# Attention on one core: row maxima split before they are turned, output projections issued one place later

## The chip, the cores and the metric

The kernel runs on one core of a Trainium2 chip. The time is the device time of one execution in microseconds (us); the median of three runs is compared. Engines are named as in the profile: PE (TensorE, matmul), PEld (its weight loads), DVE (VectorE), ACT (ScalarE), POOL (GpSimd), SP (SyncE, which issues the DMAs here).

## The reference

Sixteen batches of 1024 tokens of width 256, in float32. Cut to what matters:

```
xn = layernorm(x)
q, k, v = xn @ Wq, xn @ Wk, xn @ Wv              # 16 heads of 16, 4 groups of keys and values
scores = einsum('bqhd,bkhd->bhqk', q, k) * 0.25
s = (softmax(scores) @ v) @ Wo
g = silu(ffn(xn))                                # silu(gate) * up, weights int / 127
out = x + s * g
```

## The kernel before

The first part (`project`, up to about 740 us) makes q, k, v as float16 parts and the gate. The change leaves it alone. The second part (`attend`) runs 16 batches one behind the other. A batch has 8 half-steps (4 groups of heads by 2 halves of the queries), a half-step has 8 slots (`kt`, 128 keys each), so a batch has 64 slots `s`, and `kt = s % 8`.

In each slot each engine works through its own list, written out by hand; semaphores are all that ties them:

- PE makes four score products for this half-step (`scores`, L937: float16, 50 rows, 512 queries; on half of the array's rows) and, between them, two pairs of products for the maxima of the half-step after next (`maxima.max_scores`, L123). After the second score stands the first half of the weighted values of two slots ago (`late_values(..., 0)`, L950: float32, 32 columns of the array each, four head positions side by side), after the fourth score the second half (`late_values(..., 1)`). PE's list of a slot is thus score, maxima pair, score, values, and the same again.
- ACT takes the exponential of each score bank (L1044). Scores, turned maxima and projections share three PSUM banks in turn (`S_BANKS`, `use % S_BANKS`), each free again when ACT has read it. At `kt == 1` ACT also copies the finished output sums of the half-step before (`copy_outputs`, L1019): it waits until the last weighted values of that half-step are done, and the first values of the new half-step (PE, slot `kt == 2`) wait for the copy, since both use bank `O_BANK`.
- DVE reduces each maxima pair, 1024 scores per row, to `minus_max` (L152), two per slot, from a ring of two bank pairs.
- Once per half-step, in slot `kt == 3`, the 16 columns of `minus_max` are turned into rows: PE transposes them in float32 (`turn_max`, L960), ACT scales and copies the 16 x 128 result (L1028), POOL splits it into a float16 high and low part (L1107, L1109), and SP sends it with four DMAs into two extra rows of `q_stack` (`send_max`, L884), where the scores of the next half-step need it at `kt == 0`. There are 127 such turns here.
- In batches 1 to 15, eight slots (`PROJECT`: s = 9, 13, 17, 21, 25, 29, 33, 41) also hold the output projection of a 128-token tile of the batch before (`project`, L971, six products 128 x 128 x 256). Five of them have `kt == 1`, three `kt == 5`. On PE it stands between the fourth score and the second half of the values. ACT reads it (L1035), POOL gates and adds (L1128, L1130).

Of the kernel before, what the change touches and what calls it, by code (L numbers as in the profile page):

```python
# [26 lines left out]
P = 128  # L27
# [713 lines left out]
def attend(nc, psum, ident, maxima, x, wo_half, y_scale, gate_in, outputs, inverses, out, batches):  # L741
# [28 lines left out]


    TURN_KT = 3
    PROJECT = {s: (n // QT, n % QT) for n, s in enumerate((9, 13, 17, 21, 25, 29, 33, 41))}

    def has_maxima(b, hs):
# [22 lines left out]
    with ExitStack() as ctx:  # L798
# [13 lines left out]
        x_b = sb("x_b", [P, KT, dim])  # L812
        gate_b = sb("gate_b", [P, KT, dim])
        y_b = sb("y_b", [P, KT, dim])
        max_turned = sb("max_turned", [UNITS, HALVES, P])

        o_scaled = sem("o_scaled")
        o_high = sem("o_high")
# [2 lines left out]
        s_read = sem("s_read")  # L821
        max_split = sem("max_split")
        high_split = sem("high_split")
        gated = sem("gated")
        av_done = sem("av_done")
        o_copied = sem("o_copied")
# [16 lines left out]
        @block.sync  # L843
        def _(sp):
            sp.sem_inc(stored, stored0)
            for half in range(HALVES):
                sp.sem_inc(o_sent[half], o_sent0)

            def send_outputs(b, hs):

                g, half = hs // HALVES, hs % HALVES
                sp.wait_ge(o_copied, HALF_STEPS * b + hs + 1 + copied0)
                sp.dma_start(o_rows[b, half, g], o_sum[:, half]).then_inc(o_sent[half], 16)

            def gather_outputs(b, half):

                sp.wait_ge(o_sent[half], 16 * GROUPS * (b + 1) + o_sent0)
                sp.wait_ge(norm_done, HALVES * b + half + 1 - HALVES + norm0)
                sp.dma_start(sum_b[:, half], o_heads[b, half, :, HEAD_DIM].rearrange("h (q n) -> h q n", n=SUMS)
                             ).then_inc(sum_in, 16)  # L860
                for k in range(2):
                    heads = slice(k * HEADS // 2, (k + 1) * HEADS // 2)
                    sp.dma_start(o_b[:, half, k], o_heads[b, half, heads, 0:HEAD_DIM]).then_inc(o_in[half], 16)

            def spread_inverses(b, half):

                sp.wait_ge(inv_done, HALVES * b + half + 1)
                sp.dma_start(inverse_rows[b, half], inv_b[:, half]).then_inc(inv_sent, 16)
                sp.wait_ge(inv_sent, 16 * (HALVES * b + half + 1))
                for k in range(2):  # L870
                    heads = slice(k * HEADS // 2, (k + 1) * HEADS // 2)
                    sp.dma_start(inv_wide[:, half, k],
                                 inverses[b, half, heads].unsqueeze(1).to_broadcast([HEADS // 2, HEAD_DIM, BANK])
                                 ).then_inc(inv_in[half], 16)

            def send_max(b, hs):

                step = HALF_STEPS * b + hs + 1
                g, half = step // HALVES % GROUPS, step % HALVES
                sp.wait_ge(max_split, HALF_STEPS * b + hs + 1)  # L880
                for tile in range(2):
                    for a in range(MAX_ROWS):
                        row = tile * maxima.TILE + STACK + a
                        sp.dma_start(maxima.q_stack[row:row + 1, g, half, 2 * tile:2 * tile + 2].rearrange("p j n -> p (j n)"),  # L884
                                     maxima.max_parts[tile * 2 * QT:(tile + 1) * 2 * QT, half, a]
                                     ).then_inc(maxima.max_in[half], 16)

            for b in range(batches):
                for g in range(GROUPS):
                    for half in range(HALVES):  # L890
                        hs = HALVES * g + half
                        if hs:
                            send_outputs(b, hs - 1)
                        elif b:
                            send_outputs(b - 1, HALF_STEPS - 1)
                        if hs == 1 and b:
                            spread_inverses(b - 1, 1)
                        if hs == HALF_STEPS - 1:
                            gather_outputs(b, 0)
                        if turns_maxima(b, KT * hs + TURN_KT):  # L900
                            send_max(b, hs)
                        if hs == HALF_STEPS - 1:
                            spread_inverses(b, 0)
                        if hs == 0 and b:
                            gather_outputs(b - 1, 1)
                        if half == 0 and not (b == batches - 1 and g > 0):

                            sp.wait_ge(av_done, 2 * (SLOTS * b + HALVES * KT * g) + av0)
                            maxima.load_step(sp, b + (g > 0), (g + GROUPS - 1) % GROUPS)
                        if hs == HALF_STEPS // 2 + 1:  # L910

                            if b:
                                sp.wait_ge(summed, KT * b)
                                sp.dma_start(out_v[b - 1], y_b[:]).then_inc(stored, 16)
                            sp.dma_start(x_b[:], x_v[b]).then_inc(residual_in, 16)
                            sp.dma_start(gate_b[:], gate_v[b]).then_inc(residual_in, 16)
            send_outputs(batches - 1, HALF_STEPS - 1)
            gather_outputs(batches - 1, 1)
            spread_inverses(batches - 1, 1)
            for hq in range(2):  # L920
                sp.wait_ge(summed, KT * (batches - 1) + QT * (hq + 1))
                tiles = slice(hq * QT, (hq + 1) * QT)
                sp.dma_start(out_v[batches - 1][:, tiles], y_b[:, tiles]).then_inc(stored, 16)
            sp.wait_ge(stored, 16 * (batches + 1) + stored0)

        @block.tensor
        def _(pe):
# [27 lines left out]
            def turn_max(b, s):  # L955

                step, use = HALF_STEPS * b + s // KT + 1, S_USE[b, s, "turn"]
                pe.wait_ge(s_read, use + 1 - S_BANKS + read0)
                pe.wait_ge(maxima.ring_free, max_use(0, KT * (step - HALVES + 1), 0) + maxima.RING0)
                pe.transpose(psum[0:UNITS, use % S_BANKS, 0:P], maxima.minus_max[:, step % HALVES],  # L960
                             ident[:]).then_inc(s_filled, 1)

            def project(b, hq, t, use):

# [14 lines left out]
                    weighted_values(b - 1, s - LAG + SLOTS, part)  # L979

            pe.wait_ge(maxima.ones_done, 2)
            for b in range(batches):
                for s in range(SLOTS):
                    hs, kt = s // KT, s % KT
# [12 lines left out]
                            late_values(b, s, 0)  # L997
                    if turns_maxima(b, s):
                        turn_max(b, s)
                    if b and s in PROJECT:  # L1000
                        project(b - 1, *PROJECT[s], S_USE[b, s, "project"])
                    late_values(b, s, 1)
            for s in range(SLOTS - LAG, SLOTS):
                for part in range(2):
                    weighted_values(batches - 1, s, part)
# [4 lines left out]
        def _(act):  # L1010
# [10 lines left out]
            def read_maxima(b, s):  # L1021

                step, use = HALF_STEPS * b + s // KT + 1, S_USE[b, s, "turn"]
                half, turned = step % HALVES, psum[0:UNITS, use % S_BANKS, 0:P]
                act.wait_ge(s_filled, use + 1)
                if HALF_STEPS * b + s // KT:
                    act.wait_ge(max_split, HALF_STEPS * b + s // KT)
                nc.scalar.activation(max_turned[:, half], turned, ACT.Copy, scale=1.0 / maxima.MAX_UNIT).then_inc(s_read, 1)  # L1028

            def read_projection(b, tile, use):  # L1030

# [29 lines left out]
        def _(dve):  # L1061
# [16 lines left out]
            for b in range(batches):  # L1078
                for s in range(SLOTS):
                    hs, kt = s // KT, s % KT  # L1080
                    n_half = HALF_STEPS * b + hs
                    if kt == 0 and has_maxima(b, hs) and n_half:
                        dve.wait_ge(s_filled, S_USE[(n_half - 1) // HALF_STEPS, (n_half - 1) % HALF_STEPS * KT + TURN_KT, "turn"] + 1)
                    if has_maxima(b, hs):
                        for j in range(2):
                            unit = 2 * kt + j
# [10 lines left out]
        @block.gpsimd  # L1097
        def _(pool):
            pool.sem_inc(norm_done, norm0)

            def split_maxima(b, s):

                step, use = HALF_STEPS * b + s // KT + 1, S_USE[b, s, "turn"]
                half = step % HALVES
                pool.wait_ge(s_read, use + 1 + read0)
                pool.wait_ge(maxima.max_in[half], 2 * MAX_ROWS * 16 * (step // HALVES) + maxima.MAX_IN0)
                nc.gpsimd.tensor_copy(maxima.max_parts[:, half, 0], max_turned[:, half]).then_inc(high_split, 1)  # L1107
                pool.wait_ge(high_split, HALF_STEPS * b + s // KT + 1)
                nc.gpsimd.tensor_tensor(maxima.max_parts[:, half, 1], max_turned[:, half], maxima.max_parts[:, half, 0],  # L1109
                                        ALU.subtract).then_inc(max_split, 1)  # L1110

            def normalise(b, half):
# [18 lines left out]

            for b in range(batches):
                for s in range(SLOTS):
                    if turns_maxima(b, s):
                        split_maxima(b, s)
                    if b and s == 3:
                        normalise(b - 1, 0)
# [59 lines left out]
```

## Time and profile before

| | us |
|---|---|
| median of 3 runs (3223.94 to 3224.78) | 3224.35 |
| profiled execution, its own time | 3225.51 |
| its span, first to last instruction | 3223.7 |
| busy in the span: PE / DVE / ACT / POOL | 3108.9 / 2786.4 / 2596.8 / 788.0 |
| mean granted clock of PE, share of full | 0.989 |

Busy time of PE counts the drain of pipelined matmuls, so it reads near 100% even where PE could issue more. Of more use are the starts of neighbouring instructions on one engine, and the idle time put down to another engine in square brackets at the end of a row.

### The profile page before, as it was taken

What the parts mean: (1) busy time and instruction counts of PE and PEld (TensorE: products, weight loads), DVE (VectorE), ACT (ScalarE), POOL (GpSimd) and SP (SyncE); (2) the same over time, 40 slices, a digit from 0 to 9 for tenths busy, and PEclk for the clock granted to TensorE, in tenths of its full rate; (3) what the DMA queues carried; (4) which work ended last, traced back from release to release, by engine and by line L of the source; (5) the groups of instructions that cost most, each with busy time, mean ns of one, the idle gap of its engine ahead of it and who ended that gap; (6) DMA issues with size and microseconds to landing.
All of it is one profiled execution on the core that took longest, in us unless ns stands there. A gap on an engine that the chain in (4) does not pass through costs nothing.

```text
span 3223.7 us, 76199 instructions
## 1 busy us (share of the span) xinstructions
PE 3108.9 (96%) x30021; PEld 1083.4 (34%) x30021; DVE 2786.4 (86%) x3021; ACT 2596.8 (81%) x5025; POOL 788.0 (24%) x961
## 2 busy tenths in 40 slices
PE   6999999988999999999999999999999999999997
PEld 3666666642222222222222222222222222222222
DVE  6555556569999999999999999999999999999992
ACT  2444444436999999999999999999999999999996
POOL 3555555530020202121212122121212020202121
PEclk9999999998999999999999999999999999999998
DMA  2233322231232232323241423232223323232312
GB/s 94 88 91 91 91 81 87 88 95 32 76 66 88 61 97 55 94 57 105 54 105 47 108 59 91 82 69 85 74 86 69 87 62 94 56 97 55 103 33 94
DMA packets 323495, 253.66 MB, mean 79 GB/s; under 512 B 126848, under 2 KB 283776, under 8 KB 323200
## 3 DMA queue, kind: packets, MB, share of 16 engines
q1 hardware_dynamic: 323200, 249.56, 28.7%
q8 instruction: 206, 3.38, 0.4%
q14 instruction: 89, 0.73, 0.1%
HBM read 155.06 MB, written 93.32 MB: 77 GB/s over the span
## 4 chain that ended last, share of the span: by engine, by line
PE 68%; ACT 6%; issue 1%; DMA 1%; SPq 1%; DVE 0%; POOL 0%; ACTq 0%; POOLq 0%; DVEq 0%
PE psum L950 34%; PE psum L937 19%; PE psum L123 12%; ACT probs L1044 4%; PE psum L971 3%; ACT o_sum L1019 2%; PE psum L960 1%; DMA inverses<-inv_b 0%; DMA inv_wide<-inverses 0%; SPq L101 0%; SPq L884 0%; DMA q_stack<-max_parts 0%; POOL y_b L1128 0%; SPq L103 0%; DVE minus_max L152 0%
## 5 line engine op out<-in xcount | busy, mean ns | idle before, releaser
L152 DVE TENSOR_REDUCE minus_max<-psum 128x1 f32<-128x1024 f32 x2048 | 2352.8, 1214 | 92.9 <-PE psum L123 80.5
L1044 ACT ACTIVATE probs<-psum 128x512 f32<-128x512 f32 x4096 | 2184.4, 597 | 142.3 <-PE psum L937 81.9
L950 PE MATMUL psum<-probs,v_ones 128*32 128x256 f32 x16384 | 1309.2, 391 | 40.8 <-ACT o_sum L1019 40.8
L937 PE MATMUL psum<-q_stack,k_stack 50*128 50x512 f16 x4096 | 1249.9, 383 | 3.6 <-ACTq L1011 2.3
L123 PE MATMUL psum<-k_stack,q_stack 48*128 48x512 f16 x4096 | 1224.6, 385 | 15.7 <-DVE minus_max L152 14.5
L950 PEld LDWEIGHTS psum<-probs,v_ones 128*32 128x32 f32 x16384 | 326.4, 108 | 802.0 <-issue 413.7
L937 PEld LDWEIGHTS psum<-q_stack,k_stack 50*128 50x128 f16 x4096 | 260.4, 93 | 875.0 <-ACT probs L1044 758.3
L1107 POOL CAST max_parts<-max_turned 16x128 f16<-16x128 f32 x127 | 35.6, 280 | 1156.3 <-ACT max_turned L1028 1156.3
L472 DVE SCALAR_TENSOR_TENSOR h_t<-psum,silu_gate 128x512 f32<-128x512 f32 x192 | 132.8, 692 | 204.8 <-ACT silu_gate L712 204.8
L601 PE MATMUL psum<-xn_high,w_half 128*128 128x512 f16 x768 | 292.5, 381 | 12.4 <-issue 12.4
L601 PE MATMUL psum<-xn_low,w_half 128*128 128x512 f16 x768 | 292.2, 380 | 0.0
L1128 POOL TENSOR_TENSOR y_b<-y_b,gate_b 128x256 f32<-128x256 f32 x128 | 93.2, 728 | 803.8 <-ACT y_b L1035 803.8
L526 POOL TENSOR_TENSOR h_low<-h_t,h_high 128x512 f16<-128x512 f32 x192 | 221.9, 1156 | 241.4 <-DVE h_high L475 241.4
L712 ACT ACTIVATE silu_gate<-psum 128x512 f32<-128x512 f32 x192 | 114.6, 597 | 201.7 <-PE psum L601 199.9
L123 PEld LDWEIGHTS psum<-k_stack,q_stack 48*128 48x128 f16 x4096 | 218.6, 94 | 32.4 <-DVE minus_max L152 27.4
L601 PE MATMUL psum<-w_half,h_high 128*128 128x256 f16 x768 | 172.8, 274 | 1.3 <-POOL h_low L526 1.3
L601 PE MATMUL psum<-w_half,h_low 128*128 128x256 f16 x768 | 172.5, 274 | 0.0
L729 ACT ACTIVATE gate_t<-psum 128x512 f32<-128x512 f32 x64 | 38.2, 597 | 144.8 <-PE psum L601 144.8
L971 PE MATMUL psum<-wo_half,o_half 128*128 128x256 f16 x768 | 108.0, 279 | 14.3 <-DVE o_half L1076 14.0
L601 PEld LDWEIGHTS psum<-xn_high,w_half 128*128 128x128 f16 x768 | 75.3, 98 | 106.3 <-DVE h_t L472 17.1
L475 DVE CAST h_high<-h_t 128x512 f16<-128x512 f32 x192 | 105.0, 547 | 6.5
L1019 ACT COPY o_sum<-psum 128x512 f32<-128x512 f32 x128 | 75.4, 589 | 38.7 <-PE psum L950 38.7
(103 smaller groups left out, 1572.2 us busy)
## 6 DMA issues: line engine op xcount, KB each, us to landing
q_stack<-q_parts SPq DMA_DIRECT2D x768, 64.0 KB, 2.6
outputs<-o_sum SPq DMA_DIRECT2D x128, 256.0 KB, 2.1
x_t<-x SPq DMA_DIRECT2D x32, 512.0 KB, 4.2
q_parts<-parts SPq DMA_DIRECT2D x64, 256.0 KB, 2.3
gate_rows<-gate_t SPq DMA_DIRECT2D x32, 512.0 KB, 3.2
x_b<-x SPq DMA_DIRECT2D x16, 1024.0 KB, 8.3
gate_b<-gate_rows SPq DMA_DIRECT2D x16, 1024.0 KB, 11.3
o_b<-outputs SPq DMA_DIRECT2D x64, 256.0 KB
```

Of the source, the lines that this page charges most:

```text
L123: ins = pe.matmul(self.psum[:, self.ring_bank(at) + tile], self.q_stack[rows, g, half, j, queries], self.k_stack[rows, g, tile * BANK:(til ...
L152: self.nc.vector.tensor_reduce(self.minus_max[:, half, unit:unit + 1], self.psum[:, bank:bank + 2].rearrange("p a n -> p (a n)"), AX.X, AL ...
L472: nc.vector.scalar_tensor_tensor(h_t[:, m], psum[:, 5 + 2 * (m % 2)], H_SCALE / XN_SCALE, silu_gate[:, m % 2], ALU.mult, ALU.mult).then_in ...
L475: nc.vector.tensor_copy(h_high[:, m], h_t[:, m]).then_inc(h_high_done, 1)
L526: nc.gpsimd.tensor_tensor(h_low[:, m], h_t[:, m], h_high[:, m], ALU.subtract).then_inc(h_low_done, 1)
L601: ins = pe.matmul(out, lhs, rhs, start=(n == 0), stop=(n == len(products) - 1))
L712: nc.scalar.activation(silu_gate[:, m % 2], psum[:, 4 + 2 * (m % 2)], ACT.Silu, scale=WEIGHT_SCALE / XN_SCALE).then_inc(silu_done, 1)
L937: pe.matmul(psum[:, use % S_BANKS], maxima.k_stack[rows, g, kt * P:(kt + 1) * P], maxima.q_stack[rows, g, half, HEAD_AT[j]], start=True, s ...
L950: ins = pe.matmul(psum[32 * j:32 * j + 32, O_BANK, queries], maxima.v_ones[:, g, kt], probs[:, kt % NR, HEAD_AT[j], queries], start=(kt == ...
L971: ins = pe.matmul(psum[:, use % S_BANKS, 0:dim], lhs, rhs, start=(n == 0), stop=(n == len(products) - 1))
L1019: nc.scalar.copy(o_sum[:, half], psum[:, O_BANK]).then_inc(o_copied, 1)
L1044: nc.scalar.activation(probs[:, kt % NR, j], psum[:, use % S_BANKS], ACT.Exp, scale=SCORE_SCALE).then_inc(s_read, 1)
```

## The change

The maxima are split before they are turned. In slot `kt == 1` POOL scales `minus_max` (128 x 16), casts it to float16 and subtracts, three instructions on 128 partitions, into `max_half`. In slot `kt == 3` PE turns both parts with one float16 product of 32 columns against a float16 identity; ACT copies the 32 x 128 result as float16 into `max_rows`, from where SP sends the rows as soon as ACT has read them. PE's turn now waits for the split, DVE's first reduction of a half-step for the split instead of the turn. POOL makes two constants ahead of the first batch. On PE the projection of a `PROJECT` slot moves behind the second half of the values.

```
--- before.py
+++ after.py
@@ -772,0 +773 @@
+    SPLIT_KT = 1
@@ -815 +816,5 @@
-        max_turned = sb("max_turned", [UNITS, HALVES, P])
+        max_unit = sb("max_unit", [P, UNITS])
+        max_scaled = sb("max_scaled", [P, UNITS])
+        max_half = sb("max_half", [P, HALVES, MAX_ROWS, UNITS], F16)
+        max_rows = sb("max_rows", [MAX_ROWS * UNITS, HALVES, P], F16)
+        ident_half = sb("ident_half", [P, P], F16)
@@ -823,0 +829,2 @@
+        max_is_scaled = sem("max_is_scaled")
+        turn_consts = sem("turn_consts")
@@ -880 +887 @@
-                sp.wait_ge(max_split, HALF_STEPS * b + hs + 1)
+                sp.wait_ge(s_read, S_USE[b, KT * hs + TURN_KT, "turn"] + 1 + read0)
@@ -883 +890 @@
-                        row = tile * maxima.TILE + STACK + a
+                        row, unit = tile * maxima.TILE + STACK + a, a * UNITS + tile * 2 * QT
@@ -885,2 +892 @@
-                                     maxima.max_parts[tile * 2 * QT:(tile + 1) * 2 * QT, half, a]
-                                     ).then_inc(maxima.max_in[half], 16)
+                                     max_rows[unit:unit + 2 * QT, half]).then_inc(maxima.max_in[half], 16)
@@ -959,3 +965,3 @@
-                pe.wait_ge(maxima.ring_free, max_use(0, KT * (step - HALVES + 1), 0) + maxima.RING0)
-                pe.transpose(psum[0:UNITS, use % S_BANKS, 0:P], maxima.minus_max[:, step % HALVES],
-                             ident[:]).then_inc(s_filled, 1)
+                pe.wait_ge(max_split, step)
+                pe.matmul(psum[0:MAX_ROWS * UNITS, use % S_BANKS, 0:P], max_half[:, step % HALVES].rearrange("p a u -> p (a u)"),
+                          ident_half[:], start=True, stop=True).then_inc(s_filled, 1)
@@ -981,0 +988 @@
+            pe.wait_ge(turn_consts, 2)
@@ -999,0 +1007 @@
+                    late_values(b, s, 1)
@@ -1002 +1009,0 @@
-                    late_values(b, s, 1)
@@ -1024 +1031 @@
-                half, turned = step % HALVES, psum[0:UNITS, use % S_BANKS, 0:P]
+                half = step % HALVES
@@ -1026,3 +1033,2 @@
-                if HALF_STEPS * b + s // KT:
-                    act.wait_ge(max_split, HALF_STEPS * b + s // KT)
-                nc.scalar.activation(max_turned[:, half], turned, ACT.Copy, scale=1.0 / maxima.MAX_UNIT).then_inc(s_read, 1)
+                act.wait_ge(maxima.max_in[half], 2 * MAX_ROWS * 16 * (step // HALVES) + maxima.MAX_IN0)
+                nc.scalar.copy(max_rows[:, half], psum[0:MAX_ROWS * UNITS, use % S_BANKS, 0:P]).then_inc(s_read, 1)
@@ -1083 +1089 @@
-                        dve.wait_ge(s_filled, S_USE[(n_half - 1) // HALF_STEPS, (n_half - 1) % HALF_STEPS * KT + TURN_KT, "turn"] + 1)
+                        dve.wait_ge(max_split, n_half)
@@ -1099,0 +1106,3 @@
+            nc.gpsimd.memset(max_unit[:], 1.0 / maxima.MAX_UNIT).then_inc(turn_consts, 1)
+            nc.gpsimd.tensor_copy(ident_half[:], ident[:]).then_inc(turn_consts, 1)
+            pool.wait_ge(turn_consts, 2)
@@ -1103 +1112 @@
-                step, use = HALF_STEPS * b + s // KT + 1, S_USE[b, s, "turn"]
+                step = HALF_STEPS * b + s // KT + 1
@@ -1105,5 +1114,9 @@
-                pool.wait_ge(s_read, use + 1 + read0)
-                pool.wait_ge(maxima.max_in[half], 2 * MAX_ROWS * 16 * (step // HALVES) + maxima.MAX_IN0)
-                nc.gpsimd.tensor_copy(maxima.max_parts[:, half, 0], max_turned[:, half]).then_inc(high_split, 1)
-                pool.wait_ge(high_split, HALF_STEPS * b + s // KT + 1)
-                nc.gpsimd.tensor_tensor(maxima.max_parts[:, half, 1], max_turned[:, half], maxima.max_parts[:, half, 0],
+                pool.wait_ge(maxima.ring_free, max_use(0, KT * (step - HALVES + 1), 0) + maxima.RING0)
+                if step > HALVES:
+                    before = step - HALVES - 1
+                    pool.wait_ge(s_filled, S_USE[before // HALF_STEPS, before % HALF_STEPS * KT + TURN_KT, "turn"] + 1)
+                nc.gpsimd.tensor_tensor(max_scaled[:], maxima.minus_max[:, half], max_unit[:], ALU.mult).then_inc(max_is_scaled, 1)
+                pool.wait_ge(max_is_scaled, step)
+                nc.gpsimd.tensor_copy(max_half[:, half, 0], max_scaled[:]).then_inc(high_split, 1)
+                pool.wait_ge(high_split, step)
+                nc.gpsimd.tensor_tensor(max_half[:, half, 1], max_scaled[:], max_half[:, half, 0],
@@ -1134 +1147 @@
-                    if turns_maxima(b, s):
+                    if turns_maxima(b, s + TURN_KT - SPLIT_KT):
```

PE's list in slot s = 9 of batch 1 (`kt == 1`, with a projection), from the third score of the slot to the first values of the next. Before:

```order
L937 MATMUL psum<-q_stack,k_stack 128x512
L123 MATMUL psum<-k_stack,q_stack 128x512 x2
L937 MATMUL psum<-q_stack,k_stack 128x512
L971 MATMUL psum<-wo_half,o_half 128x256 x6
L950 MATMUL psum<-probs,v_ones 32x256 x4
L937 MATMUL psum<-q_stack,k_stack 128x512
L123 MATMUL psum<-k_stack,q_stack 128x512 x2
L937 MATMUL psum<-q_stack,k_stack 128x512
L950 MATMUL psum<-probs,v_ones 32x256 x4
```

The same place in the changed kernel (its lines are numbered a little higher: L943 scores, L956 values, L977 projection):

```order
L943 MATMUL psum<-q_stack,k_stack 128x512
L123 MATMUL psum<-k_stack,q_stack 128x512 x2
L943 MATMUL psum<-q_stack,k_stack 128x512
L956 MATMUL psum<-probs,v_ones 32x256 x4
L977 MATMUL psum<-wo_half,o_half 128x256 x6
L943 MATMUL psum<-q_stack,k_stack 128x512
L123 MATMUL psum<-k_stack,q_stack 128x512 x2
L943 MATMUL psum<-q_stack,k_stack 128x512
L956 MATMUL psum<-probs,v_ones 32x256 x4
```

The projection and the second half of the values have changed places; nothing else moved.

POOL's list in batch 1 from the slot s = 9 to s = 19, before (L1128 and L1130 gate and add a tile, L1117 to L1121 normalise a half of the outputs):

```order
L1128 TENSOR_TENSOR y_b<-y_b,gate_b 128x256
L1130 TENSOR_TENSOR y_b<-y_b,x_b 128x256
L1107 CAST max_parts<-max_turned 16x128
L1109 TENSOR_TENSOR max_parts<-max_turned,max_parts 16x128
L1117 TENSOR_TENSOR o_b<-o_b,inv_wide 128x1024
L1119 CAST o_half<-o_b 128x1024
L1121 TENSOR_TENSOR o_half<-o_b,o_half 128x1024
L1128 TENSOR_TENSOR y_b<-y_b,gate_b 128x256
L1130 TENSOR_TENSOR y_b<-y_b,x_b 128x256
L1128 TENSOR_TENSOR y_b<-y_b,gate_b 128x256
L1130 TENSOR_TENSOR y_b<-y_b,x_b 128x256
L1107 CAST max_parts<-max_turned 16x128
```

And in the changed kernel:

```order
L1118 TENSOR_TENSOR max_scaled<-minus_max,max_unit 128x16
L1120 CAST max_half<-max_scaled 128x16
L1122 TENSOR_TENSOR max_half<-max_scaled,max_half 128x16
L1141 TENSOR_TENSOR y_b<-y_b,gate_b 128x256
L1143 TENSOR_TENSOR y_b<-y_b,x_b 128x256
L1130 TENSOR_TENSOR o_b<-o_b,inv_wide 128x1024
L1132 CAST o_half<-o_b 128x1024
L1134 TENSOR_TENSOR o_half<-o_b,o_half 128x1024
L1141 TENSOR_TENSOR y_b<-y_b,gate_b 128x256
L1143 TENSOR_TENSOR y_b<-y_b,x_b 128x256
L1118 TENSOR_TENSOR max_scaled<-minus_max,max_unit 128x16
L1120 CAST max_half<-max_scaled 128x16
```

The split now stands ahead of the gating of slots 9 and 17, and the tightest place is that of s = 17: it comes behind a normalisation and the gating of slot 13, and PE's turn in s = 19 waits for it.

## Rows read from the trace of the kernel before

**Rows 1.** The page: PE's busy time; chain by engine; one steady stretch.

```profile
PE 3108.9 (96%) x30021; PEld 1083.4 (34%) x30021; DVE 2786.4 (86%) x3021; ACT 2596.8 (81%) x5025; POOL 788.0 (24%) x961
...
PE 68%; ACT 6%; issue 1%; DMA 1%; SPq 1%; DVE 0%; POOL 0%; ACTq 0%; POOLq 0%; DVEq 0%
...
1400.00:1700.00 300.00, 295.18 (x3120) 81.06 (x3118) 289.40 (x255) 282.05 (x549) 51.82 (x73) 1.00 0.30 80
```

**Rows 2.** Turns on PE: all (durations ns), then four starts in the timeline.

```profile
L960 PE MATMUL psum<-ident,minus_max x127: 277/277/278, 755.1 to 3166.8; 128*16 128x128 f32 x127
...
1575.62 0.28 PE L960 MATMUL psum<-ident,minus_max 128*16 128x128 f32 x1
...
1595.44 0.28 PE L960 MATMUL psum<-ident,minus_max 128*16 128x128 f32 x1
...
1614.51 0.28 PE L960 MATMUL psum<-ident,minus_max 128*16 128x128 f32 x1
...
1632.97 0.28 PE L960 MATMUL psum<-ident,minus_max 128*16 128x128 f32 x1
```

**Rows 3.** Timeline of a plain stretch: PE, six periods apart; DVE, ten reductions, a reciprocal.

```profile
1500.10 0.39 PE L937 MATMUL psum<-q_stack,k_stack 50*128 50x512 f16 x1
...
1506.75 0.39 PE L937 MATMUL psum<-q_stack,k_stack 50*128 50x512 f16 x1
...
1518.32 11.40 DVE L152 TENSOR_REDUCE minus_max<-psum 128x1 f32<-128x1024 f32 x10
1529.64 0.54 DVE L1065 RECIPROCAL inv_b<-sum_b 128x64 f32<-128x64 f32 x1
```

**Rows 4.** Timeline at kt == 1 without a projection, PE then ACT.

```profile
1511.69 0.38 PE L937 MATMUL psum<-q_stack,k_stack 50*128 50x512 f16 x1
1512.00 0.64 PE L950 MATMUL psum<-probs,v_ones 128*32 128x256 f32 x8
...
1512.82 0.38 PE L937 MATMUL psum<-q_stack,k_stack 50*128 50x512 f16 x1
1513.57 0.42 PE L950 MATMUL psum<-probs,v_ones 128*32 128x256 f32 x4 [0.37 <-ACT o_sum L1019]
...
1512.83 0.59 ACT L1019 COPY o_sum<-psum 128x512 f32<-128x512 f32 x1
```

**Rows 5.** The same with a projection, PE then ACT.

```profile
1589.61 0.38 PE L937 MATMUL psum<-q_stack,k_stack 50*128 50x512 f16 x1
1589.92 0.83 PE L971 MATMUL psum<-wo_half,o_half 128*128 128x256 f16 x6
...
1590.68 0.64 PE L950 MATMUL psum<-probs,v_ones 128*32 128x256 f32 x8
1591.25 0.39 PE L937 MATMUL psum<-q_stack,k_stack 50*128 50x512 f16 x1
...
1591.48 0.38 PE L937 MATMUL psum<-q_stack,k_stack 50*128 50x512 f16 x1
1592.12 0.64 PE L950 MATMUL psum<-probs,v_ones 128*32 128x256 f32 x8 [0.26 <-ACT o_sum L1019]
...
1591.39 0.58 ACT L1019 COPY o_sum<-psum 128x512 f32<-128x512 f32 x1 [0.50 <-PE psum L950]
```

**Rows 6.** PE timeline: values behind a turn; float32 transposes of the first part.

```profile
1575.83 0.64 PE L950 MATMUL psum<-probs,v_ones 128*32 128x256 f32 x8
...
49.59 1.04 PE L560 MATMUL psum<-ident,xn 128*128 128x128 f32 x8
50.46 0.38 PE L601 MATMUL psum<-xn_high,w_half 128*128 128x512 f16 x1
```

**Rows 7.** POOL: its costs (group row, timeline); DVE beside it.

```profile
L1109 POOL TENSOR_TENSOR max_parts<-max_turned,max_parts 16x128 f16<-16x128 f32 x127 | 53.1, 418 | 10.2
...
1547.88 2.14 POOL L1121 TENSOR_TENSOR o_half<-o_b,o_half 128x1024 f16<-128x1024 f32 x1
...
1550.78 0.73 POOL L1130 TENSOR_TENSOR y_b<-y_b,x_b 128x256 f32<-128x256 f32 x1
...
1543.75 6.87 DVE L152 TENSOR_REDUCE minus_max<-psum 128x1 f32<-128x1024 f32 x6
```

## Prediction before the run

> **What bounds the kernel now.** I read the page first. PE is busy 96% of the span, DVE 86%, and the chain that ended last is 68% PE [rows 1]. Busy time alone doesn't decide it: in a steady 300 us PE, DVE and ACT all read between 282 and 295 us [rows 1], and a matmul's row holds its drain. So I went to the timeline and took starts instead. The first kernel part is untouched by the change, so only the second counts; there the half-step, from one turn of the maxima to the next, is the unit. 127 turns lie between 755.1 and 3166.8 us [rows 2], 19.14 us apart on average. They come in three lengths: 1614.51 to 1632.97, 18.46 us, with no projection between them; 1595.44 to 1614.51, 19.07 us, with one (kt = 1); 1575.62 to 1595.44, 19.82 us, with two (kt = 5 and kt = 1) [rows 2].
>
> These lengths can be built from PE alone. PE's period (score, maxima pair, score, half a slot's values) is (1506.75 - 1500.10) / 6 = 1.108 us [rows 3], and a half-step has 16 of them, 17.73 us. DVE needs (11.40 - 1.21) / 9 = 1.132 us for each reduction, 1.21 us being the last one's own length [rows 3]; 16 of them are 18.11 us. So in the plain stretches DVE is the slower by 0.024 us a period and PE runs ahead, but only as far as the ring's two bank pairs allow; whatever PE does beside its periods eats this lead, and then DVE waits for PE. What PE does beside them:
> - The turn: the values behind it start 1575.83 - 1575.62 = 0.21 us later [rows 2, 6].
> - A projection: 1590.68 - 1589.92 = 0.76 us [rows 5].
> - The wait for ACT's copy of the output sums at kt = 1. Without a projection, PE's values start 1513.57 - 1512.82 = 0.75 us behind the last score, where a score is otherwise followed by values after 0.31 us (1511.69 to 1512.00): 0.44 us lost [rows 4]. With a projection it is 1592.12 - 1591.48 = 0.64, so 0.33 us lost [rows 5].
>
> The sums are 17.73 + 0.21 + 0.44 = 18.38, 17.73 + 0.21 + 0.76 + 0.33 = 19.03, and with another projection 19.79, against 18.46, 19.07 and 19.82 measured. PE's list with its waits explains the time to 0.08 us in a half-step. The kernel is bound by PE, with DVE 0.3 us behind it in a half-step without a projection.
>
> **Part 1, projections behind the values.** PE's own work stays the same: six products, eight value instructions. What moves is the moment at which the last values of the old half-step are done. Before, at kt = 1 with a projection, PE's order is score (1589.61), projection (1589.92), values (1590.68, 0.64 us long), and only then can ACT copy, at 1591.39, after 0.50 us of idle time put down to those values [rows 5]. PE has meanwhile issued the next slot's first scores and stands at 1591.48 + 0.31 with nothing to do until 1592.12. With the values ahead of the projection ACT can copy as it does without one: the copy starts 1512.83 - 1511.69 = 1.14 us after the slot's fourth score, since ACT is then the late one (exponentials), and PE's next values may start at 1513.57 - 1511.69 = 1.88 us [rows 4]. PE comes to them later than that: 0.31 to the values, 0.57 for them (1590.68 to 1591.25), 0.76 for the projection, 0.23 and 0.31 for the next scores [rows 5], which is 2.18 us. The wait is gone, with 0.30 us to spare. The old order takes 1592.12 - 1589.61 = 2.51, so 0.33 us are gained, in five slots of each of 15 batches: 75 x 0.33 = 24.7 us. The three projections at kt = 5 have no copy, their values merely change places with them: 0. ACT then reads the projection behind its copy; the projection is done about 0.31 + 0.57 + 0.76 + 0.1 = 1.74 us after the fourth score, the copy ends at 1.14 + 0.59 = 1.73, so ACT loses nothing, and the next score's exponential was not ready before that either. If this cover went, ACT has slack (exponentials are 0.60 us in their rows but 282 of 300 us busy leaves 18).
>
> What is not in the trace is the pair "values, then projection, then score". The nearest gaps are those around it now: before and behind a projection PE changes how its array is divided and the gap is about 0.1 us longer than the product's own time (last projection product to values, values to score). The old order has three such changes (score, projection, values, score) and so has the new. I take no difference; the bound is one more or one fewer change, 0.1 us in 120 projections, plus or minus 12 us.
>
> **Part 2, the turn on PE.** The old turn takes 0.21 us. Float32 transposes on the whole array at full clock, eight from 49.59 to 50.46, take 0.109 us each [rows 6]; the turn has the same 128 columns, so some 0.10 us of it is not the product. The new one is float16, one pass in place of two: half of 0.109, some 0.055 us. Whether the 0.10 us stays with it, the trace does not show: the new product uses 32 columns of the array, as the values behind it do. So it costs between 0.055 and 0.15 us. I take 0.08, near the lower end, because the row it is nearest to in shape is that of the values themselves, which follow each other on these columns without such a gap. Gain: 127 x (0.21 - 0.08) = 16 us, bounds 127 x 0.06 = 7 and 127 x 0.15 = 19.
>
> The Trainium skill bears on this in "TensorEngine Tiling (Array Packing)", Tiling Modes, Key Properties: a change of tiling mode drains TensorE, and under Restrictions a float32 transpose cannot be column-tiled. By that rule the old turn had to leave the mode of the values and pay the drain, which agrees with 0.21 against 0.109 above, and the new one need not: the sum would then sit at its 0.055 end, 3 us better than mine.
>
> **Part 3, the split on POOL.** Three instructions on 128 x 16 take the place of two on 16 x 128. Their nearest rows: 0.42 us (16 x 128), 0.73 us (128 x 256), 2.14 us (128 x 1024) [rows 7]. For 16 elements I take 0.2 to 0.4 each, with hand-overs about 1 us in all. They may start when DVE has finished the former half-step, some 1.5 us into slot 0, and PE asks for them in slot 3, over 6 us in: cover about 4 us. The tightest place is s = 17, where POOL gates a tile until 1550.78 + 0.73 = 1551.5 [rows 7] and the turn stands at about 1555.8 (1575.62 less 19.82): 4.3 us, less the 0.5 us by which PE now comes earlier. Behind PE's wait would stand all its scores. Cost: 0. ACT's read keeps its size; SP's four DMAs start earlier, since POOL no longer stands between, and the rows they write are needed five slots later: 0. DVE's first reduction of a half-step waits for a split made a half-step ago: 0. DVE's six reductions beside POOL's largest work take (6.87 - 1.21) / 5 = 1.132 us each [rows 7], no more than elsewhere, so POOL's new work doesn't slow it: 0.
>
> **Does DVE let PE have it?** A half-step without projection falls to 18.46 - 0.13 = 18.33, above DVE's 18.11; with one, 19.07 - 0.46 = 18.61. Only the 16 half-steps where a reciprocal adds about 0.46 us to DVE (1529.64, the next reduction may follow after 0.46 of its 0.54 us) [rows 3] can give some back, say 0.06 us each: 1 us.
>
> **Sum.** 24.7 + 16 - 1 = 39.7 us from the profiled execution's 3225.5: 3185.8. The median of the runs stands 1.2 us under it, so 3184.7; I say 3185. A measurement of this kernel tells about 0.2%, 6.4 us, from no change.
>
> **Rivals.**
> - The gap stays at the turn: it gives 7 us instead of 16, 3194. For it: the trace shows this 0.10 us wherever the kind of product changes, and this may be tied to the kind, not the columns.
> - The new order of projection and values costs one more change of the array, 12 us: 3197. For it: no row shows this order. Against: the count of changes is equal. With the former rival together 3206.
> - The copy is not what held PE; the wait moves to another wait on ACT, which must read the projection between copy and exponential. Then only the turn pays: 3224.4 - 16 + 1 = 3209. Against: ACT's order and instants worked out above, with 0.30 us to spare.
> - The other side: PE's turn waits for POOL. Let the three instructions with hand-overs take c. At 15 turns the cover is 3.8 us, at the other 112 some 4 to 5.6 (middle 5). The 39.7 us and 6.4 more are spent when 15(c - 3.8) + 112(c - 5) = 46, c = 5.2 us. At c = 6.4, three times the 128 x 1024 row, it would be 15 x 2.6 + 112 x 1.4 = 196 us lost: 3381. From 5.2 us it decides; rows of larger shape make 3 x 0.73 = 2.2 us, so it is nearly excluded.
> - No change within 0.2%: both savings would have to be taken back by DVE, which has 0.35 us per half-step left. Against it: the sum of PE's parts above.
>
> **Numbers.** Likeliest 0.62 (3179 to 3190), gap stays 0.17, one more change 0.10, copy doesn't matter 0.05, no change 0.03, slower 0.03. The first two and the nearer half of the third reach from 3178 to 3198. Faster 0.94, same 0.03, slower 0.03.
>
> **What would show it.** In the changed trace: ACT's copy at kt = 1 with a projection starts about 1.14 us behind the slot's fourth score, and its idle time, now 0.50 us each, is gone; PE's first values of the next slot stand 0.31 us behind the last score, not 0.64. Values stand some 0.08 us behind the turn; 0.15 would be the first rival. Half-steps measure about 18.33, 18.61 and 19.37 us. POOL's three instructions end long before the turn. I am wrong if PE waits for POOL, if projection to score is longer than 0.2 us, or if DVE's reductions become longer while POOL works.

## The result and the profile after

| | before | changed |
|---|---|---|
| median, us (4 runs each) | 3224.57 | 3198.16 (3197.20 to 3199.28) |
| profiled execution, its span | 3225.51, 3223.7 | 3199.28, 3197.5 |

The ratio is 0.9919 with a 95% interval of 0.9905 to 0.9932: 26 us faster, where 39.7 were forecast, and 0.16 us outside the range. The first term of the forecast (the moved projection) arrived in full, the second (the shorter turn) not at all.

PE's timeline of the changed kernel at kt = 1 with a projection, and ACT's copy there, are the answer to [rows 5]:

```profile
1524.07 0.38 PE L943 MATMUL psum<-q_stack,k_stack 50*128 50x512 f16 x1
1524.38 0.64 PE L956 MATMUL psum<-probs,v_ones 128*32 128x256 f32 x8
1524.95 0.83 PE L977 MATMUL psum<-wo_half,o_half 128*128 128x256 f16 x6
1525.71 0.39 PE L943 MATMUL psum<-q_stack,k_stack 50*128 50x512 f16 x1
...
1525.94 0.38 PE L943 MATMUL psum<-q_stack,k_stack 50*128 50x512 f16 x1
1526.25 0.64 PE L956 MATMUL psum<-probs,v_ones 128*32 128x256 f32 x8
...
1525.23 0.59 ACT L1026 COPY o_sum<-psum 128x512 f32<-128x512 f32 x1
```

ACT's copy starts 1525.23 - 1524.07 = 1.16 us behind the fourth score (1.14 forecast), with no idle time in brackets, and PE's next values stand 0.31 us behind the last score, where it was 0.64. From fourth score to values it is 2.18 us, as forecast, where it was 2.51.

Now the turn. PE, its load of weights for the last score shown, then ACT, in the changed kernel:

```profile
1510.53 0.38 PE L943 MATMUL psum<-q_stack,k_stack 50*128 50x512 f16 x1
1510.84 0.23 PE L966 MATMUL psum<-ident_half,max_half 128*32 128x128 f16 x1
1510.85 0.65 PE L956 MATMUL psum<-probs,v_ones 128*32 128x256 f32 x8
1511.43 0.39 PE L943 MATMUL psum<-q_stack,k_stack 50*128 50x512 f16 x1
...
1511.86 0.39 PE L943 MATMUL psum<-q_stack,k_stack 50*128 50x512 f16 x1
...
1511.86 0.09 PEld L943 LDWEIGHTS psum<-q_stack,k_stack 50*128 50x128 f16 x1 [0.32 <-ACT probs L1050]
...
1509.67 2.13 ACT L1050 ACTIVATE probs<-psum 128x512 f32<-128x512 f32 x4
1511.69 0.24 ACT L1034 CAST max_rows<-psum 32x128 f16<-32x128 f32 x1
```

And the same place in the kernel before (behind the turn of [rows 2] at 1575.62):

```profile
1575.31 0.38 PE L937 MATMUL psum<-q_stack,k_stack 50*128 50x512 f16 x1
...
1576.40 0.39 PE L937 MATMUL psum<-q_stack,k_stack 50*128 50x512 f16 x1
...
1576.64 0.39 PE L937 MATMUL psum<-q_stack,k_stack 50*128 50x512 f16 x1
...
1574.45 2.13 ACT L1044 ACTIVATE probs<-psum 128x512 f32<-128x512 f32 x4
```

The values stand 0.01 us behind the turn, so it costs PE almost nothing. But the second score of the next slot is where it was: 1511.86 - 1510.53 = 1.33 us behind the fourth score, before 1576.64 - 1575.31 = 1.33. (Without a turn it is 1.11.) Between the first and the second score of that slot there are now 0.43 us, before 0.24, where a plain slot has 0.23. What ends just before this score in both is ACT's fourth exponential: 1509.67 + 2.13 = 1511.80, and 1574.45 + 2.13 = 1576.58. That is the bank. Scores, turns and projections share three banks in turn; behind a turn the second score needs the bank of the slot's fourth score, in a plain slot that of the third.

The fourth exponential ends 1.27 us behind the start of the fourth score in both kernels, and the second score follows it by 0.06 us. So between these two scores PE has 1.33 - 1.11 = 0.22 us to spare behind a turn, and the old turn's 0.21 us lay wholly inside. No row of PE's products has this wait in brackets, before or after, since PE's earlier work is still draining meanwhile. The load of that score's weights shows it now, 0.32 us put down to ACT; such a bracket alone proves little, as the load of the first score of a slot has one of 0.41 us in plain slots too. The distance from start to start is what tells.

Starts of turns show the half-steps, answering to [rows 2]:

```profile
1416.96 0.23 PE L966 MATMUL psum<-ident_half,max_half 128*32 128x128 f16 x1
...
1436.46 0.23 PE L966 MATMUL psum<-ident_half,max_half 128*32 128x128 f16 x1
...
1455.20 0.23 PE L966 MATMUL psum<-ident_half,max_half 128*32 128x128 f16 x1
...
1473.66 0.23 PE L966 MATMUL psum<-ident_half,max_half 128*32 128x128 f16 x1
```

A half-step with two projections takes 19.50 us, one with one 18.74, one without 18.46, as before. Each with a projection lost 0.33 us, the others nothing. All three lie 0.13 us above the forecast 19.37, 18.61 and 18.33, which is just the gain that the turn was to bring.

POOL's three instructions are short, and their idle time is put down to DVE:

```profile
L1118 POOL TENSOR_TENSOR max_scaled<-minus_max,max_unit 128x16 f32<-128x16 f32 x127 | 28.1, 221 | 1226.7 <-DVE minus_max L152 1226.6
...
L1122 POOL TENSOR_TENSOR max_half<-max_scaled,max_half 128x16 f16<-128x16 f32 x127 | 27.7, 218 | 10.1
L1120 POOL CAST max_half<-max_scaled 128x16 f16<-128x16 f32 x127 | 25.0, 197 | 8.1
```

At the tight place, s = 17, the three end at 1545.58 us and PE's turn stands at 1549.07, 3.5 us later (3.2 to 4.8 in the batches 1 to 14).

### The profile page after: what moved, and what is told of

Read it like the earlier page. It is cut to its first block, busy times and chain, and to the rows that moved or that the text cites. A ratio compares the mean times of both kernels' runs of the same rounds, so it can differ in the third digit from the quotient of the medians.

```text
span 3197.5 us, 76328 instructions
## 1 busy us (share of the span) xinstructions
PE 3105.1 (97%) x30021; PEld 1063.5 (33%) x30021; DVE 2779.6 (87%) x3021; ACT 2601.6 (81%) x5025; POOL 780.8 (24%) x1090
## 4 chain that ended last, share of the span: by engine, by line
PE 69%; ACT 6%; issue 1%; DMA 0%; DVE 0%; POOL 0%; ACTq 0%; POOLq 0%; SPq 0%; DVEq 0%
PE psum L956 33%; PE psum L943 20%; PE psum L123 12%; ACT probs L1050 5%; PE psum L977 3%; ACT o_sum L1026 1%; PE psum L966 1%; DMA inv_wide<-inverses 0%; DMA inverses<-inv_b 0%; POOL y_b L1141 0%; DVE minus_max L152 0%; DMA sum_b<-outputs 0%; POOL y_b L1143 0%; DMA outputs<-o_sum 0%; ACTq L1049 0%
## 5 line engine op out<-in xcount | busy, mean ns | idle before, releaser
L956 PE MATMUL psum<-probs,v_ones 128*32 128x256 f32 x16384 | 1310.7, 391 | 21.4 <-ACT o_sum L1026 21.4
L943 PE MATMUL psum<-q_stack,k_stack 50*128 50x512 f16 x4096 | 1267.7, 383 | 2.4 <-POOL ident_half L1107 2.4
L956 PEld LDWEIGHTS psum<-probs,v_ones 128*32 128x32 f32 x16384 | 325.8, 108 | 805.8 <-issue 429.0
L943 PEld LDWEIGHTS psum<-q_stack,k_stack 50*128 50x128 f16 x4096 | 251.9, 93 | 865.9 <-ACT probs L1050 780.4
L1118 POOL TENSOR_TENSOR max_scaled<-minus_max,max_unit 128x16 f32<-128x16 f32 x127 | 28.1, 221 | 1226.7 <-DVE minus_max L152 1226.6
L977 PE MATMUL psum<-wo_half,o_half 128*128 128x256 f16 x768 | 108.3, 280 | 13.2 <-DVE o_half L1082 13.2
L1130 POOL TENSOR_TENSOR o_b<-o_b,inv_wide 128x1024 f32<-128x1024 f32 x30 | 70.9, 2362 | 196.9 <-DMA inv_wide<-inverses 196.9
```

The costliest lines, as they stand in the source:

```text
L943: pe.matmul(psum[:, use % S_BANKS], maxima.k_stack[rows, g, kt * P:(kt + 1) * P], maxima.q_stack[rows, g, half, HEAD_AT[j]], start=True, s ...
L956: ins = pe.matmul(psum[32 * j:32 * j + 32, O_BANK, queries], maxima.v_ones[:, g, kt], probs[:, kt % NR, HEAD_AT[j], queries], start=(kt == ...
L977: ins = pe.matmul(psum[:, use % S_BANKS, 0:dim], lhs, rhs, start=(n == 0), stop=(n == len(products) - 1))
```

## The experiments

Two theories stood after the result. R, the ring of banks: the turn's gain is lost in the wait above, wherever the turn stands in a slot that has no other slack. D: the gain is real on PE but DVE takes it back. All runs were compared with the kernel before, whose median was 3224.5 to 3224.8 us each time.

| kernel | median us | ratio to before, 95% interval |
|---|---|---|
| projection moved only | 3199.14 | 0.9922, 0.9909 to 0.9936 |
| maxima split only | 3223.99 | 0.9998, 0.9989 to 1.0007 |
| turn at kt = 1 | 3177.22 | 0.9854, 0.9839 to 0.9869 |
| turn at kt = 2 | 3198.36 | 0.9920, 0.9906 to 0.9933 |
| old turn at kt = 1 | 3189.33 | 0.9890, 0.9874 to 0.9906 |
| turn of 64 columns | 3198.60 | 0.9918, 0.9904 to 0.9933 |
| projections at kt = 1 | 3276.01 | 1.0159, 1.0145 to 1.0174 |
| the same, normalisation behind the split | 3216.94 | 0.9970, 0.9958 to 0.9982 |
| the same, residual in halves | 3167.40 | 0.9824, 0.9810 to 0.9837 |

**Each half of the change alone.** The kernel before with

```
-                    if b and s in PROJECT:
-                        project(b - 1, *PROJECT[s], S_USE[b, s, "project"])
                     late_values(b, s, 1)
+                    if b and s in PROJECT:
+                        project(b - 1, *PROJECT[s], S_USE[b, s, "project"])
```

> The kernel before with one edit: the projection behind the second half of the values; maxima turned and split as before. Theory R (ring): the shorter turn gained nothing, because after a turn PE's second score of the next slot waits for ACT to have read the slot's fourth score (three banks, one taken by the turn), so this alone gives all of the change: 3198 (half-steps of 18.46, 18.74 and 19.50 us). Theory D (DVE takes the turn's gain back only when the half-step is already shorter): a part of the turn's gain is real beside the projections, so this is slower than the full change by some 5 to 15 us, 3203 to 3213.

and the changed kernel with the opposite edit:

> The changed kernel with the projection put back ahead of the values; maxima split by GpSimd and turned by one half-precision product. Theory R: no gain at all, 3224 within 2 us, though values stand 0.01 us behind the turn; the second score of the next slot then stands about 0.43 us behind the first instead of 0.25. Theory D: with projection slots as slow as before DVE has its old slack and a part of 0.2 us x 127 comes through, 3200 to 3215.

Measured 3199.1 and 3224.0. The moved projection is the whole change, the split is worth 0 within 0.1%. Theory D fell with both: it had 3203 to 3213 for the first and 3200 to 3215 for the second, where even with projection slots as slow as before nothing came through. As R has it, the second score of the second kernel stands 0.43 us behind the first (1344.36 and 1344.79 in its timeline).

**The turn in another slot.** `TURN_KT = 3` becomes 1, or 2.

> The changed kernel with the turn in slot kt = 1 instead of kt = 3. There PE waits for ACT's copy of the output sums anyway (0.44 us without a projection), and with a projection the next scores come 0.76 us later, so the bank that the turn takes is no longer missed. Theory R: half-steps fall by 0.2 us, to about 18.25, 18.55 and 19.30, 25 us in all; but at one turn in each of 15 batches (s = 17) GpSimd ends its split some 1 us after PE wants it, which costs up to 15 us: 3173 to 3188. Theory D (DVE is the bound of the half-step at 18.46): nothing is gained, 3198 or slower.

> Control: the changed kernel with the turn in slot kt = 2, where PE waits for nothing else. Theory R: the second score behind the turn waits as at kt = 3, 3198 within 2 us. If merely an earlier place in the half-step helps (theory D with its lead), this lies between kt = 3 and kt = 1, near 3190.

At kt = 1 3177.2, 21 us under the change; at kt = 2 nothing. Two turns with a plain half-step between them at kt = 1:

```profile
1311.37 0.23 PE L966 MATMUL psum<-ident_half,max_half 128*32 128x128 f16 x1
...
1329.60 0.23 PE L966 MATMUL psum<-ident_half,max_half 128*32 128x128 f16 x1
```

18.23 us, so DVE did not bound the 18.46. With projections they are 18.58 and 19.35. The wait for the bank is still there at kt = 1. These are PE in that kernel, from the fourth score on, and ACT's copy:

```profile
1329.29 0.38 PE L943 MATMUL psum<-q_stack,k_stack 50*128 50x512 f16 x1
1329.60 0.23 PE L966 MATMUL psum<-ident_half,max_half 128*32 128x128 f16 x1
...
1330.63 0.39 PE L943 MATMUL psum<-q_stack,k_stack 50*128 50x512 f16 x1
1331.19 0.64 PE L956 MATMUL psum<-probs,v_ones 128*32 128x256 f32 x8 [0.18 <-ACT max_rows L1034]
...
1330.46 0.59 ACT L1026 COPY o_sum<-psum 128x512 f32<-128x512 f32 x1
```

The second score is 1.34 us behind the fourth here as well, but the values behind it had to wait for ACT's copy anyway: they start 1.90 us behind the fourth score, against 1.88 in [rows 4] without a turn, and 0.14 us behind the copy's end, against 0.15. (The bracket names ACT's read of the turn, which ended last; in the program these values wait for the copy.) One wait covers the other, and the slot kt = 3 has lost its own. One expectation missed: GpSimd was never late for slot 17 here, its split ended 0.3 to 2.2 us ahead of the turn.

**What the new product is worth once the turn stands at kt = 1.** The kernel before with the projection moved and `TURN_KT = 1`, its float32 transpose kept.

> The kernel before (float32 transpose, split behind it) with the projection behind the values and the turn in slot kt = 1. By theory R the bank is not missed there either, so half-steps without a projection reach the same 18.23 us as with the new turn; in those with one the transpose's 0.2 us comes in full, since no wait for the copy is left to hide it: 18.75 and 19.5. About 52 half-steps gain 0.2 us against the changed kernel: 3188. If the split by GpSimd is what counts wherever the turn stands, it is 3198; if the shorter turn is worth nothing at all, 3177.

3189.3. From the moved projection alone (3199.1) to the turn at kt = 1 (3177.2) are 22 us: the place alone brings 10, the new product 12 more, where the prediction had 16. So a gain of PE's time was there, but only to be had at another place. The total came as expected, the parts less exactly: half-steps are 18.28 us without a projection (turns at 1312.73 and 1331.01; 18.23 expected), 18.71 and 19.47 with one and two, so against the new product the old one costs 0.05 to 0.13 us of a half-step, nowhere its full 0.20.

**Why the values start 0.01 us behind the turn.** The changed kernel again, `TURN_KT = 3`; the left operand gets 32 more columns, zeros:

```
-        max_half = sb("max_half", [P, HALVES, MAX_ROWS, UNITS], F16)
+        max_half = sb("max_half", [P, HALVES, 2 * MAX_ROWS, UNITS], F16)
-                pe.matmul(psum[0:MAX_ROWS * UNITS, use % S_BANKS, 0:P]
+                pe.matmul(psum[0:2 * MAX_ROWS * UNITS, use % S_BANKS, 0:P]
```

> The changed kernel with a turn of 64 columns (32 of zeros beside the 32 of the maxima), so that its product divides the array another way than the values behind it. If the division of the array is what let the values start 0.01 us behind the turn, they now start some 0.15 us behind it (half of a 0.109 us product and the 0.1 us of a change). If it is the kind of number (half precision), they stay at 0.01 to 0.06. By theory R the time is 3198 in either case, since PE waits 0.2 us for ACT in that slot anyway.

PE's timeline of that kernel around a turn:

```profile
1339.37 0.38 PE L943 MATMUL psum<-q_stack,k_stack 50*128 50x512 f16 x1
1339.68 0.24 PE L966 MATMUL psum<-ident_half,max_half 128*64 128x128 f16 x1
1339.85 0.64 PE L956 MATMUL psum<-probs,v_ones 128*32 128x256 f32 x8
...
1340.70 0.39 PE L943 MATMUL psum<-q_stack,k_stack 50*128 50x512 f16 x1
```

0.17 us with 64 columns, 0.01 with 32, both half precision: it is not the kind of number. The wider product changes the division of the array and also takes a second quarter of it; which of the two costs the 0.16 us, this run does not separate. And PE's 0.16 us more in each turn left the time at 3198.6; the second score is again 1340.70 - 1339.37 = 1.33 us behind the fourth. This shows the slack of that slot from the other side.

**Using it further.** Seven of the eight projections at kt = 1, on top of the turn there (`PROJECT` slots 9, 13, 17, 25, 33, 41, 49, 57; the store and the residual's loads move to the last half-step).

> The turn at kt = 1 and also seven of the eight projections of a batch at kt = 1 (slots 9, 17, 25, 33, 41, 49, 57), one at slot 13; store and residual loads move from the sixth to the last half-step. A projection at kt = 5 costs 0.76 us, one at kt = 1 0.35 (18.58 against 18.23). Two of three move: 2 x 0.41 x 15 = 12 us under the turn-at-kt1 kernel's 3177, 3165. If the transfers moved to the batch's end collide with the next batch's, 3177 or more.

3276, slower than before, and it begins with a moved transfer. The waits of that kernel from 900 to 3100 us (total, times, longest), and its SP rows for the maxima of the second half-step of a batch:

```profile
PE psum L966 <- POOL max_half L1122: 30.3, 13, 3.5
...
PEld psum L943 <- DMA q_stack<-max_rows: 35.4, 16, 3.2
...
PE psum L943 <- DMA q_stack<-max_rows: 27.8, 14, 2.7
...
1544.81 0.58 SPq L860 DMA_DIRECT2D outputs<-o_sum  x1
1545.44 0.42 SPq L875 DMA_DIRECT2D inverses<-inv_b  x1
1550.84 1.22 SPq L879 DMA_DIRECT2D inv_wide<-inverses  x2
1552.10 3.07 SPq L891 DMA_DIRECT2D q_stack<-max_rows  x4
```

The same rows in the kernel with only the turn at kt = 1:

```profile
1218.04 0.43 SPq L875 DMA_DIRECT2D inverses<-inv_b  x1
1219.92 1.22 SPq L879 DMA_DIRECT2D inv_wide<-inverses  x2
1221.18 2.74 SPq L891 DMA_DIRECT2D q_stack<-max_rows  x4
```

From `inverses` to the transfer that waits for it are 5.4 us, there 1.9, and the rows of maxima leave 12.2 us behind their turn (1539.90), there 5.0 (1216.17). The bulk at the batch's end makes the small transfers behind it late; the normalisation waits for them, the split of slot 17 stands behind it in GpSimd's list, and PE's turn waits for the split. That is the prediction's rival "PE's turn waits for POOL", brought on by a late transfer and not by the price of the instructions. The scores of the next half-step wait for the late rows as well.

These waits are only a part of the loss. Behind them PE's granted clock fell from 1.00 to 0.50 (2.4 to 1.2 GHz) for 3 to 10 us in each batch. PE's rows around one fall, then the stretch itself:

```profile
1554.81 0.64 PE L956 MATMUL psum<-probs,v_ones 128*32 128x256 f32 x8
1558.01 0.55 PE L943 MATMUL psum<-q_stack,k_stack 50*128 50x512 f16 x1 [2.56 <-DMA q_stack<-max_rows]
...
1558.92 1.08 PE L956 MATMUL psum<-probs,v_ones 128*32 128x256 f32 x8
...
1560.89 0.92 PE L956 MATMUL psum<-probs,v_ones 128*32 128x256 f32 x8
...
1558.10:1561.50 3.40, 3.40 (x24) 0.55 (x22) 1.73 (x2) 2.02 (x4) 3.26 (x3) 0.50 0.01 2
```

From values to values PE takes 1560.89 - 1558.92 = 1.97 us there, 1.11 at the full clock. The clock stands at 0.50 for 99 us in all between 760 and 3100 us, for 41 us in the next kernel, and for none in the other kernels here. An estimate from these numbers: 99 x (1 - 1.11 / 1.97) = 43 us, so up to 43 of the 109 us between this kernel and the last one below would be the clock's and the rest the waits'.

> The kernel with seven projections at kt = 1, and GpSimd's normalisation of the second half behind the split of slot 17, no longer ahead of it. If the 5 us that each batch lost there were GpSimd's queue alone (PE's turn waited for the split behind the normalisation), this gives 3165 to 3180. If the queue of transfers is late as well (the rows of maxima left it 15 us after their turn), the next scores wait for those rows instead and it stays above 3200.

> As the one before, with the store and the loads of the residual split in two halves, the first in the sixth half-step as in the kernel before, the second in the last. If the bulk of 3 MB at the batch's end is what made the transfer queue late, this reaches 3165 (half-steps of 18.2 and 18.6, one of 19.35); if any bulk there does it, 3175 to 3200.

With the normalisation behind the split 3216.9, 59 us less: no turn waits for POOL any more, and less time passes at the low clock (by the same estimate 18 us of it are left). But the rows of maxima still came late, as its waits show:

```profile
PE psum L943 <- DMA q_stack<-max_rows: 29.2, 15, 4.2
```

With store and loads in two halves this wait is gone too and it is 3167.4, 57 us under the kernel before, 31 under the changed one, and 10 under the kernel with the turn alone at kt = 1 (12 expected for the moved projections); the fastest here. Whether it is the smaller bulk or its earlier place that counts, this run does not separate.

## Why the prediction was wrong, by its steps

- **What bounds the kernel.** PE's list with its waits: right in sum. But the list had a wait that I took for work. I gave the turn 0.21 us because the values follow it after 0.21, and left 0.03 to 0.08 us per half-step over; 0.01 to 0.02 of that was the visible tip of the wait for ACT (0.24 instead of 0.23 us between the two scores behind a turn).
- **Part 1, 24.7 us.** Right, with its place, size and count: 0.33 us in 75 slots, and 0 in the 45 at kt = 5. A half-step with one projection fell from 19.07 to 18.74 us, with two from 19.82 to 19.50. The moved projection alone measures 25.4 us.
- **Part 2, 16 us (bounds 7 and 19).** This step failed: the split and the new product alone brought 0.5 us, nothing clear of noise. PE's price of the new turn was, if anything, too high (0.08 us taken, 0.01 measured). The error is that I took the turn's time for time of the kernel. I asked whether DVE would let PE have it, and did not ask ACT: the bank order that the turn shifts by one makes a later score wait for ACT's fourth exponential, whatever PE saves between them, up to 0.22 us. Neither bound reached down to 0, since I did not rule this out but overlooked it. The sum without this term, 3225.5 - 24.7 = 3200.8, less 1.2, is 3199.6; measured 3198.2.
- **The rule of the Trainium skill** from "TensorEngine Tiling (Array Packing)", Tiling Modes, Key Properties, that a change of tiling mode drains TensorE. The traces agree (0.17 us with 64 columns against 0.01 with 32). The 0.055 us that the prediction took by that rule is nearer to PE's 0.01 than my 0.08, but would have moved the forecast 3 us further off: here PE's time was not what counted.
- **Part 3, 0.** Right: three instructions of 0.20 to 0.22 us, no wait of PE for POOL, and DVE's reductions as long as before (medians 1.214 and 1.215 us).
- **DVE.** It would have allowed the gain: 18.23 us was reached with the turn at kt = 1. The 1 us that I took off for it could not show, as there was no gain to take it from.
- **Rivals.** None had this outcome. "One more change of the array" would have given nearly the same time, 3197, by a mechanism that did not occur: from projection to score are 0.76 us for the six products, as there were from projection to values before. The measured time lies near that rival's by luck.

The prediction's "three lengths" were four. The half-step across the end of a batch has no projection and takes 18.72 us, before as after, 0.26 more than the others without one. DVE's reciprocal delays its reductions there, and PE's maxima pair stands 0.23 us behind its score instead of 0.02 or less, as the changed kernel shows:

```profile
1501.79 0.39 PE L943 MATMUL psum<-q_stack,k_stack 50*128 50x512 f16 x1
1502.02 0.39 PE L123 MATMUL psum<-k_stack,q_stack 48*128 48x512 f16 x2
...
1500.34 0.55 DVE L1071 RECIPROCAL inv_b<-sum_b 128x64 f32<-128x64 f32 x1
1500.80 3.42 DVE L152 TENSOR_REDUCE minus_max<-psum 128x1 f32<-128x1024 f32 x3
```

The first of these three reductions ends at 1501.96, 0.06 us ahead of the pair. The change doesn't touch this.

## What to carry to other kernels

When work in a shared ring of banks gets shorter, look at the use that lies one ring's length behind it, and at which engine must free that bank: measure from the last use before to the first waiting use after, not from the work to its neighbour. If that use starts right when the freeing engine is done (here 0.06 us behind it), the saving is zero there; put the work where its queue waits for something else anyway. And a transfer moved in bulk ahead of small ones can cost more than the compute it frees, the more so where PE's waits bring its clock down.

## What the runs showed of the hardware

- A product of 32 columns and the four side-by-side products of 32 columns behind it overlap in their rows: the first of them starts 0.01 us behind, although the turn's product has 128 columns to stream and the next one uses the same quarter of the array. The float32 transpose of 16 columns took 0.21 us at the same place, the half-precision product of 64 columns 0.17.
- With the clock at 0.50 instead of 1.00, PE's period from values to values was 1.97 us instead of 1.11. The falls stood behind idle stretches of PE of 1.5 to 4.2 us (2.56 us ahead of the fall at 1558.1) and lasted 3 to 10 us each; in the kernels without such waits there was none from 760 to 3100 us.
- The first score of the second part shows 2.4 us of idle time put down to POOL's constant `ident_half`. The first turn stands at 756.1 us, before at 755.1, with the maxima split alone at 754.4: no cost in time that these runs can tell.
